# A decoder layer's per-batch turn: q, k and v as three single-pass float32r products each, with v and x1's transposes ahead of the scores

**Profiler page.** How to read it: one execution, slowest core, us unless ns; L and a number is a source line. 1 busy time by engine, 2 the same in 40 slices (tenths; PEclk the granted TensorE clock), 3 DMA queues, 4 the chain that set the end, 5 groups by cost and what they waited for, 6 DMA issues and landing times.

```text
span 336.1 us, 7417 instructions
## 1 busy us (share of the span) xinstructions
PE 291.4 (87%) x2381; PEld 220.2 (66%) x2385; DVE 260.0 (77%) x731; ACT 201.3 (60%) x532; POOL 169.6 (50%) x246
## 2 busy tenths in 40 slices
PE   3668999999999999999988857667899999999992
PEld 3334667666676667666666522223699999999992
DVE  2856899999999999999896447776487788779761
ACT  2240557666766666766565448560679777977860
POOL 5234467766677666677465400002616654764153
PEclk9975999999999999999999997799999999999998
DMA  7999400122101111102110110000249777877322
GB/s 235 257 234 373 126 16 4 55 56 57 52 21 38 55 55 57 50 9 58 55 30 28 31 43 0 3 0 14 58 153 268 184 259 200 254 197 240 69 29 27
DMA packets 23448, 33.18 MB, mean 99 GB/s; under 512 B 2440, under 2 KB 18572, under 8 KB 23308
## 3 DMA queue, kind: packets, MB, share of 16 engines
q1 hardware_dynamic: 20572, 29.08, 28.3%
q0 software_dynamic: 2848, 3.75, 6.4%
HBM read 27.26 MB, written 5.56 MB: 98 GB/s over the span
## 4 chain that ended last, share of the span: by engine, by line
PE 74%; DVE 13%; issue 4%; ACT 3%; DMA 2%; POOL 1%; POOLq 1%; SPq 0%; ACTq 0%; DVEq 0%
PE mm L723 9%; PE mm L789 6%; PE mm L769 5%; PE sc L736 5%; PE tp L638 5%; PE mm L931 4%; PE sc L917 4%; PE sc L919 4%; PE sc L918 4%; PE mm L933 4%; PE mm L932 4%; PE mm L760 4%; PE sc L696 4%; PE mm L798 3%; DVE hits L1251 3%
## 5 line engine op out<-in xcount | busy, mean ns | idle before, releaser
L489 POOL DMA_INDIRECT out<-yo,idx x16 | 33.2, 2077 | 41.0 <-DVE yo L1344 38.9
L473 POOL DMA_INDIRECT xg<-rows,idx x16 | 19.9, 1244 | 42.5 <-DVE idx L1313 36.6
L723 PE MATMUL mm<-wqkv,xnT 128*112 128x512 f32 x64 | 34.5, 665 | 2.5 <-ACT xnT L514 2.5
L931 PE MATMUL mm<-w_hi,h_hi 128*112 128x256 f32 x128 | 36.6, 286 | 0.0
L425 POOL TENSOR_SCALAR spread<-mv 112x1 f32<-112x1 f32 x48 | 14.1, 294 | 44.5 <-DVE mv L1021 43.1
L1120 DVE TENSOR_TENSOR sm<-sc,tab 112x448 f32<-112x448 f32 x64 | 35.4, 610 | 0.5 <-PE sc L736 0.5
L932 PE MATMUL mm<-w_lo,h_hi 128*112 128x256 f32 x128 | 35.8, 280 | 0.0
L933 PE MATMUL mm<-w_hi,h_lo 128*112 128x256 f32 x128 | 35.8, 279 | 0.0
L917 PE MATMUL sc<-x_hi,w_hi 128*128 128x224 f32 x128 | 35.1, 275 | 0.4 <-DVE x_lo L1323 0.4
L919 PE MATMUL sc<-x_hi,w_lo 128*128 128x224 f32 x128 | 35.2, 275 | 0.0
L918 PE MATMUL sc<-x_lo,w_hi 128*128 128x224 f32 x128 | 35.1, 274 | 0.0
(11 more groups left out here) (196 smaller groups left out, 814.6 us busy)
## 6 DMA issues: line engine op xcount, KB each, us to landing
w1s<-w SPq DMA_DIRECT2D x8, 1024.0 KB, 7.2
w2s<-w SPq DMA_DIRECT2D x8, 1024.0 KB, 6.6
cx<-ctx_patches SPq DMA_DIRECT2D x16, 224.0 KB, 2.9
rows<-xr SPq DMA_DIRECT2D x16, 115.5 KB, 1.9
out<-xs SPq DMA_DIRECT2D x16, 112.0 KB, 2.5
xs<-x SPq DMA_DIRECT2D x3, 448.0 KB, 9.1
b2r<-b SPq DMA_DIRECT2D x1, 896.0 KB, 12.8
wqkv<-wqkvT SPq DMA_DIRECT2D x1, 768.0 KB, 4.7
```

What stands on the lines that cost most here:

```text
L489: pool.indirect_dma_start(out_rows, bass.IndirectOffsetOnAxis(ap=idx[:, h, e:e + 1], axis=0), yo[:, e % EU, h, :], None, compute_op=ALU.ad ...
L723: last = pe.matmul(mm[0][0:T, 0:2 * D], xnT[:, j % 2, c, :], wqkv[:, c, 0:2 * D], start=(c == 0), stop=(c == KD - 1))
L931: pe.matmul(got, h_hi[:, c, t], w2_hi[:, s, c, :], start=(c == 0), stop=False)
```

**Starting point.**

| | us |
|---|---|
| median of 3 runs | 337.88 |
| lowest and highest | 337.68, 339.22 |
| the profiled execution, its time | 337.94 |
| the profiled execution, its span | 336.1 |
| PE busy in the span | 291.4 (87%) |
| DVE busy | 260.0 (77%) |
| ACT busy | 201.3 (60%) |
| POOL busy | 169.6 (50%) |

**Reference program.**

```python
x = x + attn(layernorm(x), Wq, Wk, Wv, Wo)
x = x + xattn(layernorm(x), ctx_2048, patch_lens, W_in, b_in, g_res, g_init)
x = x + ffn(layernorm(x), Ws, bs, W1, b1, W2, b2)

def attn(x):                       # 16 heads of 16
    q, k, v = x @ Wq.T, x @ Wk.T, x @ Wv.T
    q, k = rope(q, k)
    q, k = elu(q) + 1, elu(k) + 1
    # causal, token by token:
    K_sum += k_t;  KV += k_t v_t^T
    y_t = (q_t KV) / max(q_t . K_sum, 1e-6)
    return y @ Wo.T

def xattn(h, ctx):                 # depool: a decaying sum over patches, picked at each token's patch
    return depool(rmsnorm(ctx, g_init)) + rmsnorm(h, g_res) @ W_in.T + b_in

def ffn(x):                        # each expert takes its N/E best tokens by softmax(x @ Ws + bs)
    out[routes] += route_prob * (gelu(x[routes] @ W1 + b1) @ W2 + b2)
```

**Modification.** For batches 2 to 15 (turns 0 to 13) q, k and v are each taken as three products of float32r operands, part by part, part by residue of the weight, residue of the activation by part, accumulated in PSUM. ACT writes the part of the normalised activation (a second copy out of PSUM ahead of the first), and POOL subtracts it from the copy to give the residue, between two of its layer norms. The weights are split once, on ACT and POOL, in turns -2 and -1. On PE, v's product and the transposes of x1 go ahead of the scores, and on ACT the copies of v go ahead of those of x1 and x2. The scaling of the context rows by their inverse root moves from POOL to a scale on an ACT copy. On DVE the rope takes two operations instead of three, and the masks two of 896 columns instead of four of 448.

```diff
@@ -171,6 +171,8 @@
         wqkv = sb("wqkv", [128, KD, 3 * D])
+        wqkv_hi = sb("wqkv_hi", [128, KD, 3 * D], F32R)
+        wqkv_lo = sb("wqkv_lo", [128, KD, 3 * D], F32R)
         wo = sb("wo", [128, KD, D])
...
@@ -198,6 +200,8 @@
         xnT = sb("xnT", [128, 2, KD, T])
+        xnT_hi = sb("xnT_hi", [128, 2, KD, T], F32R)
+        xnT_lo = sb("xnT_lo", [128, 2, KD, T], F32R)
         rot_a = sb("rot_a", [T, 2, 2 * D])
...
@@ -207,7 +211,7 @@
         kT = sb("kT", [128, 2, 2, T])
-        sm = sb("sm", [T, 2, H, T])
+        sm = sb("sm", [T, 2, 4, 4, T])
         qk = sb("qk", [T, D])
...
@@ -276,7 +280,8 @@
         mm = [pb(f"mm{i}", [128, 512]) for i in range(2)]
-        sc = [pb(f"sc{i}", [128, 512]) for i in range(4)]
+        sc_all = pb("sc_all", [128, 4 * 512])
+        sc = [sc_all[:, i * 512:(i + 1) * 512] for i in range(4)]
         tpb = tp[1][:].bitcast(BF16)
...
@@ -347,13 +354,13 @@
-        mask = causal.rearrange("s (c e t) -> s c e t", c=1, e=1).to_broadcast([T, 2, 2, T])
-
-        def raw(q):
-            return sc[q][0:T, 0:4 * T].rearrange("s (c e t) -> s c e t", c=2, e=2)
-
-        def masked(j, q):
-            return sm[:, j % 2].rearrange("s (c q e) t -> s c q e t", c=2, q=4)[:, :, q]
+        mask = causal.rearrange("s (q h t) -> s q h t", q=1, h=1).to_broadcast([T, 2, 4, T])
+
+        def raw(half):
+            return sc_all[0:T, half * 1024:(half + 1) * 1024].rearrange("s (q n) -> s q n", q=2)[:, :, 0:4 * T].rearrange("s q (h t) -> s q h t", t=T)
+
+        def masked(j, half):
+            return sm[:, j % 2, 2 * half:2 * half + 2]
...
@@ -434,6 +441,11 @@
                     norm_power(2, k - 2, (j + 2) % STEP, EPS_LN)
+                if has(k + 2):
+                    flat = "p k t -> p (k t)"
+                    pool.wait_ge(xnT_ready, k + 3)
+                    pool.tensor_tensor(xnT_lo[:, j % 2].rearrange(flat), xnT[:, j % 2].rearrange(flat), xnT_hi[:, j % 2].rearrange(flat).bitcast(F32),
+                                       ALU.subtract).then_inc(xnT_lo_ready, 1)
                 if has(k - 1):
...
@@ -445,6 +457,10 @@
                     pool.tensor_tensor(rot[:, j % 2], rot_a[:, j % 2], rot_b[:, j % 2], ALU.add).then_inc(rot_ready, 1)
+                if isinstance(k, int) and k in (-2, -1):
+                    c = k + 2
+                    pool.wait_ge(wqkv_hi_ready, c + 1)
+                    pool.tensor_tensor(wqkv_lo[:, c], wqkv[:, c], wqkv_hi[:, c].bitcast(F32), ALU.subtract).then_inc(wqkv_lo_ready, 1)
                 if has(k):
...
@@ -454,11 +470,7 @@
                     pool.tensor_tensor(cxr[:, j:j + 1], cxms[:, j:j + 1], const("minus_half")[0:T], ALU.pow).then_inc(cxr_ready, 1)
-                    pool.wait_ge(cxr_ready, k + 1)
-                    pool.sem_inc(pool_passed, 1)
-                    pool.tensor_scalar(hp[0:T, j, :], cx[:, j, 0:D], cxr[:, j:j + 1], None, ALU.mult).then_inc(cxn_ready, 1)
-                    pool.wait_ge(cxn_ready, k + 1)
-                    pool.tensor_tensor(hp[0:T, j, :], hp[0:T, j, :], ginit[:], ALU.mult).then_inc(hp_ready, 1)
+                    pool.tensor_tensor(hp[0:T, j, :], cx[:, j, 0:D], ginit[:], ALU.mult).then_inc(hp_ready, 1)
...
@@ -503,6 +515,8 @@
                 p = j % 2
+                if isinstance(k, int) and k == -2:
+                    act.wait_ge(ld_qkv, 16)
                 if has(k):
...
@@ -511,10 +525,14 @@
                     act.wait_ge(t1_full, k + 3)
+                    act.activation(xnT_hi[:, p].rearrange("p k t -> p (k t)"), tp[0][:, 0:KD * T], ACT.Copy).then_inc(xnT_hi_ready, 1)
                     act.activation(xnT[:, p].rearrange("p k t -> p (k t)"), tp[0][:, 0:KD * T], ACT.Copy).then_inc(xnT_ready, 1)
+                if isinstance(k, int) and k in (-2, -1):
+                    act.activation(wqkv_hi[:, k + 2], wqkv[:, k + 2], ACT.Copy).then_inc(wqkv_hi_ready, 1)
                 if has(k - 1):
                     act.wait_ge(dep_full, k)
-                    act.activation(dep[0:T, (j + 1) % 2, :], tp[1][0:T, 0:T], ACT.Copy).then_inc(dep_ready, 1)
+                    act.wait_ge(cxr_ready, k)
+                    act.activation(dep[0:T, (j + 1) % 2, :], tp[1][0:T, 0:T], ACT.Copy, scale=cxr[:, (j + 3) % STEP:(j + 3) % STEP + 1]).then_inc(dep_ready, 1)
                 if has(k):
...
@@ -532,6 +550,13 @@
                     act.activation(cxsq[:, j, :], cx[:, j, :], ACT.Square, accum_out=cxss[:, j:j + 1]).then_inc(cxss_ready, 1)
+                if has(k + 2):
+                    if isinstance(k, int) and k == -2:
+                        act.wait_ge(vzero_ready, 1)
+                    act.wait_ge(v_full, k + 3)
+                    for e in range(2):
+                        act.activation(vp[:, (j + 2) % STEP].rearrange("t (a e) f d -> t a e f d", e=2)[:, :, e, e, :],
+                                       mm[1][0:T, 0:D].rearrange("t (a e d) -> t a e d", e=2, d=DH)[:, :, e, :], ACT.Copy).then_inc(v_ready, 1)
                 if has(k - 1) and not (isinstance(k, int) and k >= B - 2):
...
@@ -541,13 +566,6 @@
                     act.activation(x1nT[:, (j + 1) % 2].rearrange("p k t -> p (k t)"), tp[0][:, 0:KD * T], ACT.Copy).then_inc(x1nT_ready, 1)
-                if has(k + 2):
-                    if isinstance(k, int) and k == -2:
-                        act.wait_ge(vzero_ready, 1)
-                    act.wait_ge(v_full, k + 3)
-                    for e in range(2):
-                        act.activation(vp[:, (j + 2) % STEP].rearrange("t (a e) f d -> t a e f d", e=2)[:, :, e, e, :],
-                                       mm[1][0:T, 0:D].rearrange("t (a e d) -> t a e d", e=2, d=DH)[:, :, e, :], ACT.Copy).then_inc(v_ready, 1)
                 if has(k + 3) and not (isinstance(k, int) and k == SLOT0):
...
@@ -682,6 +700,7 @@
                     need(pe, ends_read, k)
+                    need(pe, xnT_lo_ready, k + 2)
                     flip(tp[0], xn[:, 0, (j + 2) % STEP], KD).then_inc(t1_full, 1)
...
@@ -719,14 +738,26 @@
                     need(pe, rope_done, k + 2)
+                    if isinstance(k, int) and k < 0:
+                        for c in range(KD):
+                            last = pe.matmul(mm[0][0:T, 0:2 * D], xnT[:, j % 2, c, :], wqkv[:, c, 0:2 * D], start=(c == 0), stop=(c == KD - 1))
+                        last.then_inc(qk_full, 1)
+                        return
+                    need(pe, xnT_hi_ready, k + 3)
+                    if isinstance(k, int) and k == 0:
+                        pe.wait_ge(wqkv_lo_ready, KD)
+                    for w in (wqkv_hi, wqkv_lo):
+                        for c in range(KD):
+                            pe.matmul(mm[0][0:T, 0:2 * D], xnT_hi[:, j % 2, c, :], w[:, c, 0:2 * D], start=(w is wqkv_hi and c == 0), stop=False)
+                    need(pe, xnT_lo_ready, k + 3)
                     for c in range(KD):
-                        last = pe.matmul(mm[0][0:T, 0:2 * D], xnT[:, j % 2, c, :], wqkv[:, c, 0:2 * D], start=(c == 0), stop=(c == KD - 1))
+                        last = pe.matmul(mm[0][0:T, 0:2 * D], xnT_lo[:, j % 2, c, :], wqkv_hi[:, c, 0:2 * D], start=False, stop=(c == KD - 1))
                     last.then_inc(qk_full, 1)
                     need(pe, kT_ready, k + 1)
-                    need(pe, sm_ready, k * 4)
+                    need(pe, sm_ready, k * 2)
                     need(pe, logit_read, k - 2 + HEAD if not isinstance(k, int) or k >= 2 else 0)
...
@@ -756,8 +787,15 @@
                     need(pe, v_ready, (k + 2) * 2)
-                    for c in range(KD):
-                        last = pe.matmul(mm[1][0:T, 0:D], xnT[:, j % 2, c, :], wqkv[:, c, 2 * D:3 * D], start=(c == 0), stop=(c == KD - 1))
+                    if isinstance(k, int) and k < 0:
+                        for c in range(KD):
+                            last = pe.matmul(mm[1][0:T, 0:D], xnT[:, j % 2, c, :], wqkv[:, c, 2 * D:3 * D], start=(c == 0), stop=(c == KD - 1))
+                        last.then_inc(v_full, 1)
+                        return
+                    for t, w in ((xnT_hi, wqkv_hi), (xnT_hi, wqkv_lo), (xnT_lo, wqkv_hi)):
+                        for c in range(KD):
+                            last = pe.matmul(mm[1][0:T, 0:D], t[:, j % 2, c, :], w[:, c, 2 * D:3 * D],
+                                             start=(w is wqkv_hi and t is xnT_hi and c == 0), stop=(t is xnT_lo and c == KD - 1))
                     last.then_inc(v_full, 1)
...
@@ -781,13 +819,13 @@
                     qs = (2 * half, 2 * half + 1)
-                    need(pe, sm_ready, k * 4 + qs[1] + 1)
+                    need(pe, sm_ready, k * 2 + half + 1)
                     for c in range(2):
                                 last = pe.matmul(mm[0][32 * q:32 * q + 32, c * T:(c + 1) * T], vp[:, j, h].rearrange("t f d -> t (f d)"),
-                                                 sm[:, j % 2, h, :], start=(e == 0), stop=(e == 1))
```

(32 more changed lines are left out.)

**Effect.** The kernel now needs 1.6% more time.

| | us |
|---|---|
| median of 4 runs after | 343.06 (342.19 to 343.98) |
| median of 4 runs before, beside them | 337.78 (337.58 to 339.22) |
| ratio | 1.0164, 95% interval 1.0132 to 1.0196 |
| span of the profiled execution | 341.2, before 336.1 |

The kernel became slower by 1.6%, 5.3 us. The forecast had the direction and some 2 us of it.

The account below looks back on a forecast made before the run. PE and a DVE, ACT and POOL loop both bound the turn at 10.28 us. About 3 us lost over 13 turns, less about 0.8 us gained in the filling, was summed as +2 us: 340.0 us, range 335.5 to 342.0.

Parts of the forecast that it names:

- TensorE's saving does not show in the turn: Loop: PE saves about 0.8 us a turn, but a DVE, ACT and POOL loop also takes 10.28 us, so PE waits.
- The subtraction between POOL's two norms lengthens the turn: POOL, each turn: 0.70 us subtraction starts x1's norm 0.33 us later; turn some 10.5 us, 3 us over 13 turns.
- The shorter rope: DVE, each turn: the shorter rope gives back about 0.1 us of the subtraction's delay.
- The filling gains 0.8 us: Pipeline filling: gains about 0.8 us, since q, k and v of batch 2 sit on its chain.
- The other side of the forecast: Subtraction finds a gap on POOL, DVE sets about 9.95 us a turn, some 333.5 us; faster by over 0.5% had 0.22.

**Why the direction was right and the size too small.**

The main cause of the loss of 5.3 us is the work that the split gave to POOL: the two subtractions that make the residues of the weights and of the activations. With the two residues written by ScalarE as zeros, and every product on TensorE left in place, the kernel took 334.83 us instead of 343.06; with float32 products and the rest of the change it took 333.89 us, 1.1% below the 337.9 us of before. That the zeros as operands changed TensorE's clock is no rival in the loop: from 60 to 160 us the granted clock was 1.00 in the profiled execution of every kernel.

The loss falls into two parts, told by POOL's sum of the rope's halves, which comes once a turn. Up to the fifth of these sums, the filling of the pipeline, the kernel after fell 3.41 us behind, and over the eleven turns to the sixteenth another 1.92 us.

- **TensorE's saving does not show in the turn: right, but the saving was half of what was forecast.** The prediction said that a loop over DVE, POOL and ACT is as tight as TensorE, 10.28 us, so that TensorE's 0.8 us would not show. The turn is 10.11 us with single-pass products and no subtraction, and 10.11 us with float32 products. By the chain of waits the products of q, k and v took 2.22 us in the first and 2.63 us in the second: they saved 0.41 us, where the prediction took 18 units of 0.105 us, 1.89 us, against 2.73 us. In both runs the way from x2's aggregate to x1's next normalisation took 3.06 us and the rest of the turn 7.05 us, and TensorE's weight loads wait for DVE twice a turn, 0.45 and 0.21 us in the first and 0.41 and 0.23 us in the second. Which operation of that loop is the tightest was not tested.
- **The subtraction between POOL's two norms lengthens the turn: right, and a little less than forecast.** The prediction took 0.70 us for the operation and 10.5 us for the turn, 3 us in all. The operation took 0.67 us, and the turn 10.46 us instead of 10.29: from x2's aggregate to x1's normalisation 3.40 us instead of 3.16. The shorter rope gave back 0.07 us (from its start to the masks' start 1.20 us instead of 1.27), where the prediction took 0.1 us without a row for it. Over the eleven turns the loss is 1.92 us. Without this subtraction the turn fell to 10.11 us and the time to 336.81 us.
- **The filling gains 0.8 us: wrong, it lost 3.41 us.** This is the step that failed. The prediction priced only the products of batch 2, and the split of the weights, two subtractions of 1.8 us on POOL, stands in its sum at nothing. The products did get faster (by the chain of waits 2.58 us instead of 3.52, at a granted clock of 0.62 instead of 0.50). What it left out is that POOL's work holds DVE. A DVE operation of 48 columns that starts during POOL's sum of the rope ended in both kernels with POOL's work, 1.28 us after its start before and 3.06 us after, since the subtraction followed the sum at once; a maximum over 16 columns went from 0.56 to 2.57 us in the same way. Together that is 3.8 us longer, on a stage where DVE is in the chain. The price shows best between the two runs without the activations' subtraction: with the weights' subtraction gone as well the third sum of the rope came at 29.00 us instead of 32.16, and the kernel took 334.83 us instead of 336.81. With the weights' subtraction alone off POOL, DVE's two operations took 1.29 and 0.56 us and the kernel 338.54 us, 4.5 us less by the medians and 2.7 us less by the span of its profiled execution, the slowest of ten.
- **The hold is not the whole of it; TensorE's clock moves the filling as well.** Against before, the kernel after is 1.24 us late at the first sum, 1.50 at the second, 2.90 at the third, 3.26 at the fourth and 3.41 at the fifth. From the third sum to the fourth it took 13.37 us before, 13.73 us after, 12.25 us without the weights' subtraction and 12.27 us without the activations'. The first two kernels have a stretch at 1.2 GHz that falls into it (granted clock 0.50 from 28 to 32 us before, 0.50 from 38 to 40 us after), and the last two were at 2.4 GHz from 34 to 46 us. So about 1.5 us of what each of these two runs won back in the filling came in the interval in which the clock was higher, though against before the same interval cost only 0.36 us. Why the level fell is open: without the weights' subtraction it did not, and there as in the kernel after TensorE had waited 2.19 us just ahead of that stretch. The 1.24 us at the first sum arose before any weight was subtracted. The first input came 0.34 us later, ScalarE now makes another copy first (0.26 us), and q and k of batch 0 took 3.72 instead of 2.67 us, which they also did with both subtractions off POOL; why is open. The three come to more than 1.24 us, since before DVE took up q and k 0.5 us after they were done.
- **The other side of the forecast** said 9.95 us a turn and 333.5 us if the subtraction did not set the turn. With both subtractions off POOL, a run that leaves the residues out, it was 10.11 us a turn and 334.83 us. The filling was then 0.87 us shorter than before, near the 0.8 us of the forecast, but not by its route alone: with float32 products it was 1.65 us shorter.

The Trainium skill, page "SBUF — State Buffer", section "Who interferes with whom", says that a DVE instruction with two SBUF inputs contends with a GpSimd instruction that reads SBUF, through the port pair that the two engines share. The trace agrees: the product of two SBUF operands (48 columns) was held until POOL was done, and the division of q took 0.75 us beside the subtraction and 0.39 us without it. Of a DVE instruction in a 2-port mode, which `tensor_scalar` can enter under conditions, the same section says that whoever issues first has the pair for the whole instruction and the other is fully blocked. The maximum over 16 columns is a `tensor_scalar` with one SBUF input and was held until POOL was done (2.57 us, and 0.17 us in a steady turn, beside a POOL operation of one column); whether it ran in such a mode the trace does not show. The reduction of 256 columns at 21.65 us, while POOL summed the rope, took 0.42 us and was not held.

**What to carry to other kernels.**

When work moves to an engine with time to spare, ask two things of it: what stands behind it in that engine's order, and which operations of other engines it holds while it runs. A kernel whose TensorE is on the chain throughout may still have a second loop of the same length beside it; shorten the two together, or the gain becomes a wait. Here the half of the change without the split (the order, the fewer DVE operations and the context's scale on ScalarE) held all of the gain, 4 us, and it showed only when it was timed alone.

**What the runs showed of the hardware.**

In the kernel after, a DVE operation held by POOL was not let in between two POOL operations that followed each other at once: it waited through the sum of the rope (13.97 to 15.24 us) and the subtraction (15.21 to 17.02 us), 3.06 us in all for 48 columns. The run without the activations' subtraction repeats it, 3.06 us and, for the maximum over 16 columns, 2.57 us. At a granted clock of 1.00, a single-pass float32r product of 512 columns took 0.25 us by the chain of waits of the kernel without POOL's subtractions (six in 1.05 + 0.46 us), where a float32 product of the same columns took 0.88 us as two instructions (1.77 us for four, in the run with float32 products and the new order).
